# A second decay buffer in SBUF for the first 19 tiles of a state-space scan

### What is the reference?

```python
delta = softplus(einsum('ble,fe->blf', u, dt_w) + dt_b)
Bt = einsum('ble,ne->bln', u, Bp_w) + Bp_b
Ct = einsum('ble,ne->bln', u, Cp_w) + Cp_b

def step(h, inp):
    d_, b_, c_, u_ = inp
    dA = jnp.exp(d_[..., None] * A)
    h = dA * h + (d_ * u_)[..., None] * b_[:, None, :]
    y = jnp.einsum('ben,bn->be', h, c_)
    return (h, y)
```

### Which lines change?

Odd tiles below 19 take their decay from a third buffer, in SBUF: the part of `du` that chunk 3 uses later. Decays of tiles 2 to 18 wait for the scan two tiles back instead of the one before. Even tiles below 19 stay in banks 2 and 3; from tile 19 the two PSUM buffers are used by turns. The rows of B of tiles 1 and 3 go to banks 4 and 5, drive 2 is made right behind drive 1, and the dt projections of chunks 2 and 3 move from tiles 1 to 4 and 6 to 9 to tiles 3 to 6 and 12 to 15, with ScalarE's steps that keep them.

```diff
-SINGLE = 13
+IN_PSUM = 19
+IN_SECOND = (1, 3)
+KEEP_SECOND = 10
+ROWS_OVER = {0: None, 1: None, 2: 0, 3: 1, 4: 2}
 def decay_slot(k):
-    return 0 if k < SINGLE else k % 2
+    return 2 if k < IN_PSUM and k % 2 else k % 2
...
-        b_bank = ps[:, 0:2, :].rearrange("p r s -> p (r s)")
-        decay = [ps[:, 2 + 2 * r:4 + 2 * r, :].rearrange("p r s -> p (r s)") for r in range(2)]
+        b_banks = [ps[:, r:r + 2, :].rearrange("p r s -> p (r s)") for r in (0, 4)]
+        decay = [ps[:, 2 + 2 * r:4 + 2 * r, :].rearrange("p r s -> p (r s)") for r in range(2)] + [du[:, EC - 1, :]]
...
-                    if k == SINGLE:
+                    if k == IN_PSUM:
                         act.wait_ge(dt_pre.sem, dt_pre.at(b, NH * 3))
                         alone(act)
-                    if k > 0:
-                        act.wait_ge(scan_ready.sem, scan_ready.at(b, k if k < SINGLE else k - 1))
+                    if k > 1:
+                        act.wait_ge(scan_ready.sem, scan_ready.at(b, k - 1))
...
                 for k, (c, n) in enumerate(SCAN_TILES):
-                    if k == SINGLE // 2 - 1:
-                        keep_step(2)
-                    if k + LEAD == SINGLE:
-                        keep_step(3)
                     if k + LEAD + 1 < TILES_IN_SCAN and BY_POOL[k + LEAD + 1]:
                         copy_b(k + LEAD + 1)
                     if k + LEAD < TILES_IN_SCAN:
                         decay_of(k + LEAD)
+                    if k == KEEP_SECOND:
+                        keep_step(2)
+                    if k == IN_PSUM - LEAD - 1:
+                        keep_step(3)
...
                 def state_rows(k):
-                    if k > 0:
-                        wait_b_used(pe, b, k - 1)
+                    over = ROWS_OVER.get(k, k - 1)
+                    if over is not None:
+                        wait_b_used(pe, b, over)
                     for half in range(NH):
-                        last = mm(ps[:, half, :], pick_state[:, SCAN_TILES[k][1], :],
+                        last = mm(ps[:, 4 * (k in IN_SECOND) + half, :], pick_state[:, SCAN_TILES[k][1], :],
...
                 state_rows(0)
+                state_rows(1)
                 project_step(1, 1)
-                state_rows(1)
                 state_rows(2)
...
-                    for c, first in ((2, 1), (3, SINGLE // 2)):
+                    for c, first in ((2, 3), (3, KEEP_SECOND + 2)):
...
                     if k == 1:
                         make_drive(1)
-                    if k == 2:
                         make_drive(2)
```

More of the change, by code:

```diff
@@ L1033, in copy_b @@
                     act.wait_ge(drive_pooled.sem, drive_pooled.at(b, at - 1))
-                    nc.scalar.activation(b_rows[:, at % 2, :], b_bank, ACT.Copy).then_inc(b_copied.sem, 1)
+                    nc.scalar.activation(b_rows[:, at % 2, :], b_banks[k in IN_SECOND], ACT.Copy).then_inc(b_copied.sem, 1)
                 decay_of(0)
@@ L1347, in _ @@
                         add_share(k - 2)
-                    for c, first in ((2, 1), (3, SINGLE // 2)):
+                    for c, first in ((2, 3), (3, KEEP_SECOND + 2)):
                         if first <= k < first + 4:
                             part = k - first
+                            if part == 0 and c == 2:
+                                wait_b_used(pe, b, IN_SECOND[-1])
+                                alone(pe)
                             if part == 0 and c == 3:
@@ L1883, in make_drive @@
                     dve.wait_ge(scan_ready.sem, scan_ready.at(b, k + 1 - RING))
-                    tt(drive[k % RING], du[:, SCAN_TILES[k][0], :], b_bank, ALU.mult).then_inc(drive_made.sem, 1)
+                    tt(drive[k % RING], du[:, SCAN_TILES[k][0], :], b_banks[k in IN_SECOND], ALU.mult).then_inc(drive_made.sem, 1)
                 make_drive(0)
```

### What did one profiled run look like?

The page is one execution under the profiler, slowest core; times in us unless marked ns, Lnnn a source line. Parts: engine busy times, 40 slices in busy tenths (PEclk is TensorE's granted clock), DMA queues, the critical chain, the costliest instruction groups (busy, mean ns, idle before and its releaser), DMA issues.

```text
span 5148.3 us, 70454 instructions
## 1 busy us (share of the span) xinstructions
PE 4343.1 (84%) x20739; PEld 1932.9 (38%) x20739; DVE 3924.9 (76%) x6749; ACT 2201.1 (43%) x2939; POOL 2323.7 (45%) x1526
## 2 busy tenths in 40 slices
PE   6878998788978888788987889879898788988986
PEld 2316342263413534144341633316333163422633
DVE  6797768877598776977669776797767977688774
ACT  1452355424454244532545325452354423554243
POOL 1593117831286312952139522494116931178312
PEclk8879898798978899788997889879898788987998
DMA  6350424414243222423134231441414404244042
GB/s 210 132 179 36 77 70 155 166 40 77 72 159 138 65 52 96 168 105 79 39 120 172 77 79 44 143 168 51 91 64 139 172 36 75 70 154 170 30 87 70
DMA packets 189136, 531.26 MB, mean 103 GB/s; under 512 B 23772, under 2 KB 68160, under 8 KB 181248
## 3 DMA queue, kind: packets, MB, share of 16 engines
q1 hardware_dynamic: 180312, 502.16, 31.9%
q0 software_dynamic: 8368, 23.73, 1.4%
HBM read 457.92 MB, written 67.11 MB: 102 GB/s over the span
## 4 chain that ended last, share of the span: by engine, by line
PE 43%; DVE 22%; issue 18%; POOL 8%; ACT 4%; DVEq 3%; DMA 1%; SPq 1%; POOLq 0%; ACTq 0%
POOL buf_scan L819 6%; DVE part_max L2032 5%; PE ps L1449 5%; DVE buf_scan L1903 5%; PE ps L1540 5%; PE ps L1261 4%; PE ps L1481 3%; PE ps L1522 3%; PE ps L1387 3%; PE ps L1213 2%; PE ps L1407 2%; DVE buf_du L1927 2%; PE ps L1235 2%; PE ps L1326 2%; PE ps L1281 2%
## 5 line engine op out<-in xcount | busy, mean ns | idle before, releaser
L819 POOL TENSOR_TENSOR buf_scan<-buf_scan,buf_decay 128x1024 f32<-128x1024 f32 x512 | 1195.3, 2355 | 153.4 <-DVE buf_scan L1903 153.4
L2032 DVE TENSOR_REDUCE part_max<-ps 128x1 f32<-128x512 f32 (+3 forms) x1216 | 730.0, 656 | 193.9 <-PE ps L1484 119.7
L1026 ACT ACTIVATE ps<-buf_delta,neg_a 128x1024 f32<-128x1024 f32 x512 | 572.5, 1118 | 679.6 <-DVE buf_scan L1903 676.1
L1117 ACT ACTIVATE buf_decay<-ps 128x1024 f32<-128x1024 f32 (+2 forms) x640 | 593.8, 938 | 593.8 <-PE ps L1522 591.0
L1301 PE MATMUL ps<-buf_scan,ident 64*64 64x512 f32 x4096 | 761.1, 827 | 36.0 <-POOL buf_scan L819 35.0
L864 POOL TENSOR_SCALAR_AFFINE_SELECT buf_decay<-buf_decay 128x256 f32<-128x256 f32 (+1 forms) x384 | 190.0, 498 | 1139.1 <-ACT buf_decay L1117 1137.8
L1291 PE MATMUL ps<-w_v,pick_state 96*128 96x512 bf16 x1024 | 419.6, 502 | 322.8 <-DVE xT L1884 170.7
L1903 DVE TENSOR_TENSOR_SCAN buf_scan<-ps,xT 128x1024 f32<-128x1024 f32 x256 | 581.2, 2280 | 25.1 <-ACT ps L1026 25.1
L1903 DVE TENSOR_TENSOR_SCAN buf_scan<-ps,xn 128x1024 f32<-128x1024 f32 x256 | 581.8, 2280 | 16.6 <-ACT ps L1026 16.2
L1291 PEld LDWEIGHTS ps<-w_v,pick_state 96*128 96x128 bf16 x1024 | 68.8, 105 | 920.0 <-DVE xn L1884 370.1
L1540 PE MATMUL ps<-buf_decay,buf_du 128*32 128x512 f32 (+3 forms) x3072 | 327.8, 499 | 11.2 <-POOL buf_decay L864 10.7
(11 more groups left out here) (264 smaller groups left out, 7322.2 us busy)
## 6 DMA issues: line engine op xcount, KB each, us to landing
buf_decay<-c_rows_dram SPq DMA_DIRECT2D x512, 512.0 KB, 3.9
buf_u<-qk_parts SPq DMA_DIRECT2D x192, 128.0 KB, 5.2
buf_decay<-sorted_h_dram SPq DMA_DIRECT2D x27, 640.0 KB, 5.8
sorted_out_dram<-buf_scan SPq DMA_DIRECT2D x27, 640.0 KB, 3.3
w_stream<-in_w_moe SPq DMA_DIRECT2D x8, 2048.0 KB, 10.0
w_stream<-w_sorted SPq DMA_DIRECT2D x8, 2048.0 KB, 7.7
buf_y<-in_c_trig SPq DMA_DIRECT2D x8, 2048.0 KB, 9.0
buf_delta<-w_sorted SPq DMA_DIRECT2D x9, 1792.0 KB, 8.8
```

Source lines behind the costliest of these rows:

```text
L819: nc.gpsimd.tensor_tensor(scan[:, k % RING, :], scan[:, k % RING, :], c_rows[:, k % RING, :], ALU.mult).then_inc(read_out.sem, 1)
L1026: nc.scalar.activation(decay[decay_slot(k)], delta[:, c, :], ACT.Exp, scale=neg_a[:, n, c:c + 1]).then_inc(decay_ready.sem, 1)
L1117: nc.scalar.activation(probs_view(n % PROBS, cols, heads), heads_view(2 + 2 * (n % SLOTS), cols, heads), ACT.Exp, scale=float(DH) ** -0.5) ...
L2032: nc.vector.tensor_reduce(part_max[:, i, s0 // HALF, heads[0]:heads[-1] + 1], raw_view(bank, cols, heads), AX_X, ALU.max)\
```

### How fast was the old version?

| What | Value |
|---|---|
| median of 3 runs | 5142.61 us (5138.75 to 5145.97) |
| profiled execution, its own time | 5150.18 us |
| its span in the trace | 5148.3 us |
| TensorE (PE) busy | 4343.1 us, 84% |
| VectorE (DVE) busy | 3924.9 us, 76% |
| ScalarE (ACT) busy | 2201.1 us, 43% |
| GpSimd (POOL) busy | 2323.7 us, 45% |
| scans, 512 of 2280 ns | 1163.0 us on VectorE |
| products with C, 512 of 2355 ns | 1195.3 us on GpSimd |

### Faster or slower?

Change in run time: +0.87%.

The kernel got slower, by 0.9%: 5188.01 us median against 5143.24 us, a ratio of 1.0087 (95% interval 1.007 to 1.0105). The profiled execution spans 5185.4 us where the one of before spans 5148.3 us, 37.1 us more.

The account below looks back on a forecast made before the run. GpSimd, shut out by nine two-SBUF-input scans, was taken to bound the first 19 tiles: 54 + 21 + 2.3 gives 77 to 78 us against 72.3. Likeliest loss 4.6 a batch, times eight 37 us: forecast 5180 us, range 5115 to 5212.

Parts of the forecast that it names:

- The main cause: First 19 tiles: nine odd-tile scans reading both inputs from SBUF and GpSimd instructions reading SBUF exclude each other, both ways.
- one decay buffer for all of the first 19 tiles: Before the change, ScalarE writes each decay only after the previous scan ends; VectorE waits 1.34 us for it.
- The gain on offer: Tiles 0 to 19: VectorE's own work is some 60 of 72.3 us, so at most 12 us a batch come free.
- strongest rival: Scans do not exclude GpSimd; nearly 10 of the 12 us come free per batch, for 5065 us; chance of faster 0.24.
- The sum up to tile 19: GpSimd's 54 us of work, 21 for nine excluding scans, 2.3 before its first product: 77 to 78 us against 72.3.
- The drive that waits: At drive 16, a backlog of GpSimd also holds back the du it reads; no separate size given.
- After tile 19: Later chunks have no slack to give the loss back; no further loss was priced there.
- the predicted 4.6: Likeliest loss in us per batch, from a range of 3 to 6, times eight batches: 37 us.

### Why was the prediction right?

**The main cause.** The prediction said that a scan whose two inputs lie in SBUF would shut out GpSimd's instructions that read SBUF, and be shut out by them, and that GpSimd, nearly as full as VectorE, would set the pace. The exclusion happened, in both directions. In the trace of the changed kernel a scan that found GpSimd at work lasted 4.25 us instead of 2.28, and GpSimd's instructions that met such a scan lasted 4.35 instead of 2.35. Two kernels without the dt projections of chunks 2 and 3 differ in the place of the odd tiles' decays alone: with all nine of a sequence in SBUF the kernel took 5190 us, with seven of them in PSUM 5083. With the projections kept and nineteen such scans a sequence it took 5331. The Trainium skill, "SBUF — State Buffer", section "Who interferes with whom", says that a VectorE instruction with two SBUF inputs contends with a GpSimd instruction that reads SBUF. The trace agrees: a scan with its decay in PSUM beside GpSimd left both at 2.28 and 2.35 us.

**Where the time went.** The prediction spoke of one decay buffer for all of the first 19 tiles. The kernel before has one up to tile 12 and two in PSUM from tile 13 on, so there was no such wait to free behind tile 13. In the mean of the eight sequences the change gained 4.2 us from the scan of tile 0 to that of tile 13 (48.96 against 53.15), lost 7.1 from there to tile 19 (25.81 against 18.74) and 1.7 from there to the end of the scans (138.78 against 137.05). Of the 7.1, 4.75 in the first sequence is VectorE's wait for a GpSimd that lagged, and 2.1 the scan of tile 15, which found GpSimd at work.

**The gain on offer.** At most 12 us a sequence were said to be free, and nearly 10 of them if nothing shut GpSimd out. With the dt projections left out and all but two of the exclusive scans gone, the way from tile 0 to tile 19 fell to 62.6 us, from 74.8 with all nine; in the kernel before it is 71.9 in the mean, 9.3 more. So the way to a faster kernel that the prediction named as its strongest rival is what the runs show when the buffer lies in PSUM; they show it without those projections only.

**The sum up to tile 19.** It was put at 77 to 78 us and measured 74.76 in the first sequence. Two of its terms were off, to opposite sides. The nine scans were to cost GpSimd their whole 2.29 us each, 21 in all. Seven of them made a GpSimd instruction last 2.0 us longer (4.35 for 2.35), that of tile 1 made one 0.9 longer, and that of tile 15 none. So GpSimd's busy time in the stretch, 68.1 us, was 14 above the 54.2 of its 23 instructions. Its idle time behind its first product, which the sum put at nothing, came to 4.3 us; 2.2 of it lie behind the scan of tile 15, which had itself waited for GpSimd and for whose result GpSimd then stood. So GpSimd did not set the pace alone: 2.4 + 54.2 + 13.9 + 4.3 = 74.8.

**The drive that waits.** A backlog of GpSimd was said to hold back the `du` (delta times u, of chunk 1) that VectorE needs for the drive of tile 16 (`du` times a row of B). VectorE waited 4.75 us there, which took back all that the change had gained by tile 13 in that sequence, 4.6 us.

**After tile 19.** The prediction let the loss run on unchanged to the end of the stage, since later chunks have no slack. In fact it grew by 1.7 us. VectorE idled 1.6 us a sequence from tile 19 to the end of the scans (0.1 in the kernel before). In the first sequence 0.37 of it was a scan that waited for a drive of GpSimd, and 0.94 a drive that waited for rows of B, which TensorE spread late after standing 2.13 us for a product of GpSimd. With seven of the decays in PSUM, and without the dt projections of chunks 2 and 3, this idle time was 0.15. With the new order and all decays in one PSUM buffer this stretch was as long, 138.74 us, but there a scan waited 0.8 to 1.6 us for a sum of TensorE. So 2.9 us up to tile 19 and 1.7 behind it make 4.6 a sequence. That is the predicted 4.6 in another split: that the figure was met so closely is luck, as a loss too large up to tile 19 and one left out behind it cancelled.

**The total.** 8 x 4.6 = 37 us against a measured difference of 37.1 in the profiled spans and 45 in the medians, whose interval, 36 to 54, holds both; the forecast 5180 stands 8 us under the measured 5188. What the medians hold beyond the scan stages was not traced to a cause.

**The new order of the work** (rows of B, dt projections, ScalarE's steps) went unpriced in the prediction apart from the early rows. With all decays of the first 19 tiles in one PSUM buffer and the order kept, the scan stage took 209.75 us a sequence, 0.8 above before and 3.8 below the change; the whole took 5167 us, 20 above before. Of these, some 14 us lie outside the scan stages, and that part is open.

### What carries over to other kernels?

Before a second buffer goes to SBUF, count the SBUF inputs of the instruction that will read it: in this kernel one more such input on VectorE tied it to a GpSimd that had little time to lose, and the freed wait came back larger. Check also where the old buffer really costs a wait: here tiles 13 to 18 had two buffers already, so that nothing could be gained there. An engine whose busy time grows while its instructions and their shapes stay the same may be waiting inside them: compare the mean of one with the kernel before, and look for the other engine's instruction that ends where it resumes. And where two engines exclude each other, add up what cannot overlap, here GpSimd's 54.2 us of work and what the scans put on top of it, as neither engine need be full by itself: in this stretch of the kernel before, VectorE was busy for 62.0 and GpSimd for 55.5 of 72.25 us.

### What did the runs show of the hardware that was not expected?

The price of a meeting is a little less than the length of the instruction that is waited for: a scan of 2.28 us made a GpSimd instruction 2.0 us longer (4.35 for 2.35). A scan that had waited ended 2.14 us after the GpSimd instruction ahead of it, and a product that had waited ended 2.16 us after the scan, where alone they take 2.28 and 2.35. The Trainium skill, "SBUF — State Buffer", section "SBUF: two separate sides", says that whichever of the two starts first gets the shared port pair for the whole instruction, and the other fully blocks. The trace agrees but for that overlap of 0.14 to 0.2 us. And such a wait does not show as idle time: in the profile the waiting instruction is a longer busy one.
